# Attention and mixture-of-experts kernel: denominators inverted in rows of sixteen, GpSimd takes the twelfth step's low half, projection and query jobs behind the twelfth step

### Which function is being tuned?

```python
def xattn(x, context, Wq, Wk, Wv, Wo, bo):          # x (16, 256, 128), context (16, 1601, 96)
    q = (x @ Wq).reshape(B, Nq, 16, 64).transpose(0, 2, 1, 3)
    k = (context @ Wk).reshape(B, Nc, 16, 64).transpose(0, 2, 1, 3)
    v = (context @ Wv).reshape(B, Nc, 16, 64).transpose(0, 2, 1, 3)
    attn = softmax(einsum('bhid,bhjd->bhij', q, k) * 64 ** -0.5, axis=-1)
    out = einsum('bhij,bhjd->bhid', attn, v)
    return out.transpose(0, 2, 1, 3).reshape(B, Nq, 1024) @ Wo + bo

x = x + xattn(layernorm(x), ctx, Wq, Wk, Wv, Wo, bo)
x = x + moe(layernorm(x))       # router: top 4 of 32 experts in the 2 best of 4 groups, plus a shared expert
```

### Which lines change?

The denominators are laid out as 64 partitions of 16 instead of 8 of 128; the exponentials of the last key (e_row) come beside them by a second DMA, a reduction adds the two, and the reciprocal works on 64 x 16. GpSimd makes p_lo of step 12 instead of step 11, VectorE that of step 11. One M job moves from step 10 to step 2. Z and both Q jobs, which stood ahead of the output product of step 10, behind it, and behind that of step 11, now all stand behind that of step 11. On VectorE the small steps at a group's end (`batch_stats`, `late_steps`) stand behind the last p_lo instead of at the end of the pass t = 11.

```diff
@@ -81,7 +81,8 @@
             o_all = sb(whole, "o_all", [P, 3, NQ])
         o_lo = sb(stack, "o_lo", [P, 3, NQ], F32R)
         y_sum = sb(stack, "y_sum", [P, NQ])
-        den = sb(stack, "den", [NT, P])
+        den = sb(stack, "den", [GQ // 16, 2, 16])
+        inverse = sb(stack, "inverse", [GQ // 16, 16])
         rwT = sb(stack, "rwT", [P, E])
         rb_rows = sb(stack, "rb_rows", [P, E])
         earlier = sb(stack, "earlier", [P, N_EGROUP, N_EGROUP])
@@ -234,9 +235,9 @@
 
         both = lambda t: t.rearrange("p a b -> p (a b)")
 
-        PLACES = {2: ("MM", "M"), 3: ("MM", "M"), 4: ("MM", "MM"), 5: ("MM", "M"), 6: ("MM", "M"),
-                  7: ("MM", "MM"), 8: ("MM", "MM"), 9: ("MM", "MM"), 10: ("MM", "MM"), 11: ("", "T"),
-                  12: ("Z", "Q", "Q")}
+        PLACES = {2: ("MM", "MM"), 3: ("MM", "M"), 4: ("MM", "MM"), 5: ("MM", "M"), 6: ("MM", "M"),
+                  7: ("MM", "MM"), 8: ("MM", "MM"), 9: ("MM", "MM"), 10: ("MM", "M"), 11: ("", "T"),
+                  12: ("", "", "ZQQ")}
         EXTRA = {1: {3: "V", 5: "U"}, 2: {5: "L", 3: "N"}, 3: {5: "R"}}
         KINDS = "MULNRZVTQ"
 
@@ -297,7 +298,7 @@
             return [(tile[0:DC, BANK:3 * NQ], where[0:DC, 0:NQ]),
                     (tile[2 * DT:DC, last], where[DC:P, 0:NQ])]
 
-        POOL_STEPS = (3, 5, 7, 9, 11)
+        POOL_STEPS = (3, 5, 7, 9, 12)
         DVE_STEPS = tuple(s for s in range(S) if s not in POOL_STEPS)
 
         def slot(s):
@@ -344,13 +345,15 @@
                              m_row[:, :].bitcast(F32)).then_inc(s_ml, 16)
 
             def send_denominators(g):
+                sp.wait_ge(s_el, g + 1)
+                sp.dma_start(den[:, 1, :], e_row[:, g % 2, :].rearrange("a (c d) -> a c d", d=16)).then_inc(s_dl, 16)
                 sp.wait_ge(s_oe, g + 1)
-                sp.dma_start(den[:, :], oT[DC:OW, :].rearrange("o (a b) -> o a b", b=P)).then_inc(s_dl, 16)
+                sp.dma_start(den[:, 0, :], oT[DC:OW, :].rearrange("o (a b) -> o a b", b=16)).then_inc(s_dl, 16)
 
             def spread_inverted(g):
 
                 sp.wait_ge(s_rc, 2 * g + 2)
-                sp.dma_start(r_rows[g % 2].rearrange("(a b) -> a b", b=P), den[:, :]).then_inc(s_rd, 16)
+                sp.dma_start(r_rows[g % 2].rearrange("(a b) -> a b", b=16), inverse[:, :]).then_inc(s_rd, 16)
                 sp.wait_ge(s_rd, 16 * (g + 1))
                 sp.wait_ge(s_on, g)
                 sp.dma_start(r_rep[:, :], r_rows[g % 2:g % 2 + 1, :].to_broadcast([DC, GQ])).then_inc(s_rr, 16)
@@ -526,7 +529,7 @@
                     pool.wait_ge(s_ex, g * S + s + 1)
                     pool.tensor_tensor(p_lo[:, slot(s), :], p_full[:, (g * S + s) % 2, :],
                                        p_hi[:, slot(s), :].bitcast(F32), ALU.subtract).then_inc(s_lo_pool, 1)
-                    if s == 11 and i == 1:
+                    if s == 12 and i == 1:
                         deviations(b + 2, slice(0, 4))
                     if s == 9 and g == 0:
                         pool.tensor_copy(B_hi[:, :, :, :], B_raw[:, :, :, :]).then_inc(s_Bh, 1)
@@ -768,10 +771,10 @@
                     pv(t - 2)
                     side_jobs(at[t][1])
                 pv(S - 2)
+                side_jobs(at[S - 1][2])
                 if g == NG - 1:
                     pv(S - 1)
                     return
-                side_jobs(at[S - 1][2])
                 pe.wait_ge(s_ml, 16 * (g + 2))
                 pe.wait_ge(s_ex, n + (S - 1))
                 if i == NGB - 1:
@@ -1100,11 +1103,10 @@
 
             def invert_denominators(g):
 
-                dve.wait_ge(s_dl, 16 * (g + 1))
-                dve.wait_ge(s_el, g + 1)
-                dve.tensor_tensor(den[:, :], den[:, :], e_row[:, g % 2, :], ALU.add).then_inc(s_rc, 1)
+                dve.wait_ge(s_dl, 32 * (g + 1))
+                dve.tensor_reduce(inverse[:, :], den[:, :, :].rearrange("p t q -> p q t"), AX.X, ALU.add).then_inc(s_rc, 1)
                 dve.wait_ge(s_rc, 2 * g + 1)
-                dve.reciprocal(den[:, :], den[:, :]).then_inc(s_rc, 1)
+                dve.reciprocal(inverse[:, :], inverse[:, :]).then_inc(s_rc, 1)
 
             def divide_first(g):
 
@@ -1320,9 +1322,13 @@
                 lo(0)
                 for t in range(2, S):
                     if t == S - 1:
-                        side_jobs(at[t][0])
                         lo(t - 1)
                         lo(t)
+                        if i == 1:
+                            batch_stats()
+                        elif g:
+                            late_steps(g - 1)
+                        side_jobs(at[t][0])
                     elif t == HALF:
                         side_jobs(at[t][0])
                         lo(t - 1)
@@ -1342,10 +1348,6 @@
                     side_jobs(at[t][1])
                     if g and t == 4:
                         invert_denominators(g - 1)
-                    if i == 1 and t == S - 2:
-                        batch_stats()
-                    elif g and t == S - 2:
-                        late_steps(g - 1)
                     if g == NG - 1:
                         for q in (2 * t - 4, 2 * t - 3):
                             if q < NP:
```

### Where does the old version spend its time?

The page is one execution under the profiler, slowest core; times in us unless marked ns, Lnnn a source line. Parts: engine busy times, 40 slices in busy tenths (PEclk is TensorE's granted clock), DMA queues, the critical chain, the costliest instruction groups (busy, mean ns, idle before and its releaser), DMA issues.

```text
span 3265.0 us, 39933 instructions
## 1 busy us (share of the span) xinstructions
PE 3182.3 (97%) x14510; PEld 2464.7 (75%) x14510; DVE 2676.5 (82%) x4840; ACT 2128.5 (65%) x2642; POOL 1379.2 (42%) x893
## 2 busy tenths in 40 slices
PE   7999999999999999999999999999999999999999
PEld 5777777777777777777777777777777777777787
DVE  5788888888888888888888888888888888888766
ACT  4566666666666666666666666666666666675555
POOL 4334434344343443334433444334443344225565
PEclk9999999999999999999999999999999999999999
DMA  2000000000000000000000000000000000115453
GB/s 81 6 27 11 20 17 6 27 11 27 11 22 11 27 11 11 22 10 27 11 27 6 27 11 14 24 6 27 11 27 11 22 11 11 50 26 112 112 133 76
DMA packets 39897, 92.87 MB, mean 28 GB/s; under 512 B 9875, under 2 KB 11668, under 8 KB 39316
## 3 DMA queue, kind: packets, MB, share of 16 engines
q1 hardware_dynamic: 39700, 90.31, 9.9%
HBM read 86.88 MB, written 2.88 MB: 27 GB/s over the span
## 4 chain that ended last, share of the span: by engine, by line
PE 75%; DVE 20%; issue 3%; ACT 1%; POOL 1%; DMA 0%; POOLq 0%; SPq 0%; DVEq 0%; ACTq 0%
PE side L595 10%; PE st L655 9%; PE st L657 9%; PE op L668 8%; PE op L671 8%; PE st L660 8%; PE op L674 8%; DVE m_part L1268 7%; DVE p_lo L1251 3%; DVE o_all L1119 2%; DVE o_lo L1124 2%; DVE o_all L1112 2%; PE st L796 2%; PE st L798 2%; PE st L797 2%
## 5 line engine op out<-in xcount | busy, mean ns | idle before, releaser
L527 POOL TENSOR_TENSOR p_lo<-p_full,p_hi 128x1024 fp32r<-128x1024 f32 x320 | 862.4, 2695 | 1741.1 <-ACT p_hi L960 1741.1
L1268 DVE TENSOR_REDUCE m_part<-side 128x1 f32<-128x400 f32 x2016 | 1067.4, 565 | 355.1 <-PE side L595 342.0
L957 ACT ACTIVATE p_full<-st 128x1024 f32<-128x1024 f32 x768 | 786.8, 1025 | 504.9 <-PE st L660 496.6
L960 ACT ACTIVATE p_hi<-st 128x1024 fp32r<-128x1024 f32 x768 | 784.6, 1022 | 0.0
L595 PE MATMUL side<-cT_hi,qT_hi 96*128 96x400 f32 x2016 | 585.7, 356 | 12.3 <-DVE m_part L1268 11.4
L1251 DVE TENSOR_TENSOR p_lo<-p_full,p_hi 128x1024 fp32r<-128x1024 f32 x448 | 545.8, 1218 | 53.5 <-ACT p_hi L960 50.4
L655 PE MATMUL st<-qT_hi,cT_hi 97*128 97x512 f32 x1664 | 536.1, 403 | 6.9 <-DMA qT_hi<-m_row 6.6
L657 PE MATMUL st<-qT_lo,cT_hi 96*128 96x512 f32 x1664 | 524.5, 396 | 0.0
L595 PEld LDWEIGHTS side<-cT_hi,qT_hi 96*128 96x128 f32 x2016 | 378.2, 188 | 175.2 <-DVE m_part L1268 61.8
L668 PE MATMUL op<-p_hi,v_hi 128*97 128x512 f32 x1536 | 482.7, 395 | 5.9 <-DVE p_lo L1251 5.0
L671 PE MATMUL op<-p_lo,v_hi 128*97 128x512 f32 x1536 | 481.2, 394 | 0.0
(11 more groups left out here) (180 smaller groups left out, 3456.4 us busy)
## 6 DMA issues: line engine op xcount, KB each, us to landing
w_rep<-w_rows SPq DMA_DIRECT2D x64, 512.0 KB, 6.5
r_rep<-r_rows SPq DMA_DIRECT2D x64, 384.0 KB, 3.1
keys_nat<-in_ctx_keys SPq DMA_DIRECT2D x16, 672.0 KB, 6.0
keys_tur<-in_ctx_turned SPq DMA_DIRECT2D x16, 600.4 KB, 4.9
gud_raw<-in_moe_w SPq DMA_DIRECT2D x2, 1152.0 KB, 9.0
out_x<-x SPq DMA_DIRECT2D x8, 256.0 KB, 2.0
x<-in_x SPq DMA_DIRECT2D x1, 1920.0 KB, 13.4
qT_hi<-m_row SPq DMA_DIRECT2D x64, 4.0 KB
```

The source lines that it names most:

```text
L527: pool.tensor_tensor(p_lo[:, slot(s), :], p_full[:, (g * S + s) % 2, :], p_hi[:, slot(s), :].bitcast(F32), ALU.subtract).then_inc(s_lo_poo ...
L957: act.activation(p_full[0:m, now, :], made, ACT.Exp, scale=SCALE)
L960: act.activation(p_hi[0:m, slot(s), :], made, ACT.Exp, scale=SCALE).then_inc(s_ex, 1)
L1268: dve.tensor_reduce(m_part[:, k % NT, k // NT:k // NT + 1], where[:, 0:MAXW], AX.X, ALU.max).then_inc(s_drain, 1)
```

### How fast was the old version?

| what | value |
|---|---|
| time, median of 3 (range) | 3267.3 us (3264.28 to 3268.1) |
| the profiled execution's own time, its span | 3266.79 us, 3265.0 us |
| TensorE busy | 3182.3 us, 97% |
| VectorE busy | 2676.5 us, 82% |
| ScalarE busy | 2128.5 us, 65% |
| GpSimd busy | 1379.2 us, 42% |
| p_lo on GpSimd (L527), on VectorE (L1251), mean of one | 2695 ns, 1218 ns |
| one maxima reduction on VectorE (L1268), mean | 565 ns |
| adding e_row to den (L1105), reciprocal (L1107), 8 partitions x 128, median | 334 ns, 941 ns |
| granted TensorE clock, mean | 0.995 |

### What happened to the run time?

About level: a run takes 0.27% less time than it did.

The changed kernel takes 3258.11 us (median of 12 runs, 3256.74 to 3261.46) against 3267.29 us for the kernel before (12 runs): a ratio of 0.9973, 95% interval 0.9964 to 0.9982. It is faster by 9.2 us (0.27%) where 3289 us was forecast.

A forecast was written before the change was run, and what follows sets the result against it. TensorE, busy 97% of the span, was taken as the bound. A net loss of 0.5 us a group over 63 groups (+31 us), less perhaps 5 to 10 us of waits on maxima, gave 3289 us, range 3236 to 3309.

The forecast's parts named there:

- the new order at a group's end: End of each group: 0.5 us gained, 1.05 us of new stall, net loss 0.5 us over 63 groups, +31 us.
- the shorter reciprocal, with a lighter tenth step: Denominators and step 10: would give back perhaps 5 to 10 us of waits on maxima.
- The hold on y_sum: Group's end: GpSimd's later subtraction holds VectorE's small steps, so the second query job waits a mean of 1.05 us.
- The gain at the group's end: Projection no longer waits for o_lo (22.6 us in all); product of step 11 0.2 us late; net 0.5 us a group.
- the side that was given a chance of 0.24: The whole kernel: the changed one is faster than before, chance 0.24, against 0.68 for slower.
- the strongest way to the other side: Group's end: small steps precede GpSimd or don't delay y_sum, 0.5 us a group stays gained, about 3237 us.

### Why was the prediction wrong?

**What decided the outcome.** VectorE's denominator work in step 4 of a group became short: a sum of two operands and a reciprocal of 8 x 128 took 1.3 to 1.7 us, a reduction and a reciprocal of 64 x 16 take 0.4 us. With that part alone, the kernel took 3237.19 us against 3266.67, a gain of 29.5 us. All the rest of the change, made alone, took 3281.25 us, a loss of 14.6 us. The two together gave 9.2 us, less than the 14.9 us that the two would add up to.

**The steps that failed: two sizes in the sum, both on the slow side.** The forecast put the new order at a group's end at a net loss of 31 us, and the shorter reciprocal, with a lighter tenth step, at a gain of 5 to 10 us. The runs put the first at 14.6 us and the shorter denominators at 29.5 us alone, or some 23 us in the new order. Neither correction would have turned the sign alone: 14.6 us of loss is more than 10 us of gain, and 31 us of loss is more than 29.5 us. Both were needed. By group, the trace of the changed kernel has 0.46 us of loss by the new hold, 0.40 us of gain at the end, 0.30 us of loss in step 3 and 0.47 us of gain in steps 5 and 6; the whole group became 0.10 us shorter.

**The denominators: priced as a side remark.** The forecast gave them "5 to 10 us of waits on maxima" and named no row for it. TensorE's visible wait for the maxima reductions was 11.4 us over the span. That row is no bound. With the new denominators alone, all idle time ahead of those matmuls went from 12.3 to 0.0 us, while steps 5 and 6 together shrank by 0.48 us a group, 30 us over 63 groups. Of these, 16.4 us stood in TensorE's busy time, which fell from 3182.3 to 3165.9 us with the same matmuls. The time from one step's first score matmul to the next's shows it (step 6 took 3.47 us where it takes 3.10), and so does the chain that ended last: VectorE's maxima reductions were 7% of it before, 2% after. The maxima jobs of steps 4 to 6 share two banks that VectorE drains in order, and VectorE came to them late from the denominators. In one group its next maxima reductions began 1.64 us after the start of the denominators' work before the change; after it they began 0.79 us after that start, and it was VectorE that waited.

**Where those 29.5 us come from.** Mostly from VectorE's time. With one unused operation of 0.73 us put behind the new reciprocal the kernel took 3255.44 us. Against the kernel before on the same chip (3265.04 us) 9.6 us of gain remained, so some 20 of the 29.5 us went back. The padded work took 1.10 us, and the old one 1.28 us in two kinds of group and 1.49 and 1.72 us in the other two. The first two kinds were back at their old time to 0.04 us, and the other two kept 0.22 and 0.43 us: the gain that remained is in the groups where the old work was longest. It was longest because the old sum was slow there. It read two SBUF operands and took 0.52 and 0.73 us in those groups, 0.31 in the others, while GpSimd worked on the context; the reduction took 0.17 us throughout. That match is read from the traces; a run with the old sum on the new layout wasn't made. The Trainium skill, "SBUF — State Buffer", section "Who interferes with whom", says that a VectorE instruction with two SBUF inputs contends with a GpSimd instruction that reads SBUF, that `tensor_scalar` can contend in its two-port modes, and that `tensor_reduce` never does on trn2. The traces agree on all three: 0.73 us against 0.31 for the sum, 2.20 against 0.17 for a TENSOR_SCALAR, and 0.19 for a TENSOR_REDUCE beside GpSimd.

**The hold on y_sum: right mechanism, half the size.** The forecast said that GpSimd's later subtraction would hold one of VectorE's small steps, that y_sum (the running sum which frees the projection's bank) would come late, and that the second query job would wait 1.05 us a group on the mean (0.5, 0.5, 1.8 and 1.4 by kind of group). With GpSimd made to wait for the small steps, the group's end went from 7.19 to 6.73 us and the kernel from 3258.11 to 3232.43, so the hold is 0.46 us. In microseconds of the kernel this is the largest error of the sum: 0.59 us over 63 groups is 37 us. By kind of group the hold was 0.07, 0.22, 0.94 and 0.56 us. In the group with the largest one, three terms were too large: the subtraction took 2.40 us and not 2.79, five small steps and not three got ahead of the hold, and what was left behind it took 0.6 us and not 1.2.

**The gain at the group's end: nearly right.** Forecast 0.5 us a group. Without the hold the end takes 6.73 us instead of 6.98, and step 11 takes 2.81 instead of 2.96: 0.40 us. How much of this is the new order and how much the maxima job that left step 10 wasn't separated.

**Left out: what the moved maxima job costs.** The forecast counted the job that leaves the tenth step as a gain only. In step 2 it lengthened step 3 by 0.30 us (3.44 to 3.74), 19 us over 63 groups. Putting it back at step 10 took that away and left the kernel at 3259.21 us, since the end then takes 0.16 us and step 11 0.15 us more. The move is neutral.

**The side and the range.** The measured 3258 us lies inside the range of 3236 to 3309 us, but on the side that was given a chance of 0.24. That it lies inside says little, as the misses partly cancel: the hold was put 37 us too high and the denominators 13 to 25 us too low, which both made the forecast too slow, while the cost in step 3 (19 us) and 6 us of the gain at the end went the other way. The forecast named as the strongest way to the other side that the small steps slip in ahead of GpSimd or don't delay y_sum. In two of four kinds of group they nearly did (0.07 and 0.22 us), but over all kinds the hold is there and costs some 26 us; the kernel is faster by what happens in steps 5 and 6.

### What carries over to other kernels?

A small operation on few partitions can stand ahead of a queue that the bounding engine needs. Price it by its place in that queue, by how late it makes the reductions behind it, and not by the visible wait that names them. Measure a stage from one start to the next on the bounding engine, since its busy time and its wait rows can hide a stretch. When VectorE's subtraction meets GpSimd's, which of the two starts first decides 2 us here, so order them with a semaphore or choose an operation that isn't held.

### What did the runs show of the hardware?

- The time of a reciprocal on VectorE follows the columns and not the partitions: 128 x 2 took 0.17 us, 64 x 16 0.24, 128 x 64 0.55, 8 x 104 0.73 and 8 x 128 0.94 us, on the mean some 6 ns a column ((0.94 - 0.17) / 126).
- VectorE and GpSimd can hold each other, up to the end of the one that began first: a TENSOR_SCALAR of 128 x 8 took 2.20 us instead of 0.17, and VectorE's subtraction, started 0.09 us after GpSimd's, took 3.35 us instead of 1.22. The other way round, GpSimd's subtraction took 3.39 us where VectorE's had started 0.07 us ahead of it, and 2.61 us where VectorE's was nearly over. Beside GpSimd a TENSOR_REDUCE kept its 0.19 us and a VectorE addition with one operand in PSUM its 0.41 us.
- So VectorE's time is not additive. Put behind the new denominators, 0.73 us of unused work a group cost some 20 us. A pad of 1.2 us cost 122 us (3359.39 against 3237.19), as one kind of group lost the race to GpSimd and TensorE's clock fell behind it.
- TensorE's granted clock was 1.00 before that hold; TensorE then stood idle for 2.11 us, and the granted clock was 0.50 (1.2 GHz) in the 4.4 us behind that, where two output matmuls took 1.05 us instead of 0.62.
